# A two-layer graph network on one core: sums of the first graph layer on VectorE, expert rows by gathers, and a ring of five expert pairs

## The chip, the core and the metric

The kernel runs on one core of a Trainium2 chip. A core has five engines that run their own instruction streams and wait for each other by semaphores: TensorE (PE, matrix products, with its weight loads as PEld), VectorE (DVE), ScalarE (ACT), GpSimd (POOL) and SyncE (SP). SP, ACT and POOL also issue DMA transfers, which 16 DMA engines carry between device memory and the core's SBUF. PE writes its products into PSUM. The metric is the device time of one execution in microseconds.

## The reference

The input is a graph of 625 nodes with 256 features and 20625 edges, sorted by destination. There are two layers of the same build: a graph part and an attention part, added to `x`, then a mixture of experts, added to `x`.

```python
xn = _layernorm(x, axis=-1)
x = x + _L0_gnn_ref(xn, src, dst, edge_type_8, ...) + _L0_mix_ref(xn[None], ...)[0]
x = x + _L0_ffn_ref(_layernorm(x, axis=-1)[None], ...)[0]      # 8 experts, top 2, hidden 1024
xn = _layernorm(x, axis=-1)
x = x + _L1_gnn_ref(xn, edge_weight1, ...) + _L1_mix_ref(xn[None], ...)[0]
x = x + _L1_ffn_ref(_layernorm(x, axis=-1)[None], ...)[0]      # 64 experts, top 2, hidden 512
```

`_L0_gnn_ref` sums `H[src, etypes]` by destination, where `H` is built from four basis matrices with eight relation types. `_L0_mix_ref` is linear attention with two layernorms around a feed-forward part of width 1024. `_L1_gnn_ref` takes for each destination a sum, a weighted sum and a maximum of its neighbours' 128-wide rows. In both mixtures each node goes to two experts, so 1250 rows pass through the experts in all.

## The kernel before

The nodes stand in five tiles of 125 rows. The stages follow each other, each written out for every engine.

**First graph layer** (38 to 348 us in the profiled run). The edges go in 55 groups (`EG`) of three columns of 125. For a group DVE makes three one-hots of the sources (`one_hot`, L1884), a one-hot of the destinations in a window of 16 nodes, and the product of this window with 13 coefficients per edge (`weighted`; tensor-tensor operations all have the helper's line L1612). PE multiplies them (`window_sums`, L948, 15 products into PSUM), ACT copies the sums to SBUF (`keep_sums`, L1439), and POOL adds them into the matrix `adj5` at the window's place with three instructions of 400, 320 and 320 elements (`add_sums`, L647 to L653). Lists called `order` weave in the attention's pieces on each engine between groups: at group 24 DVE does the first layernorm, at 48 the second.

**First experts** (348 to 560). After a layernorm and a router, DVE counts a row number for each node and expert (`rowf`, L2043, copied into `put`). ACT has filled `xs` (4 MB of device memory) with zeros, POOL scatters the 1250 rows there with ten instructions (`dispatch`, L671), and ACT reads blocks of 128 rows of one expert back. PE then adds the experts' bias (`expert_bias`, L1032) and counts degrees and their prefix sums for the second layer (L1114, L1120), and begins the blocks, of which there are at least 14 (`NFULL`). A block is: transpose (`turn_block`, L1076), scaling by DVE (`keep_block`, L2061), hidden product (L1088), result product (L1099), copy by DVE (`keep_y`, L2070). SP loads both weights of a block, two blocks ahead: W1 when the hidden product two blocks back is done, W2 when the result is. Results go to `fys`, and after the last block POOL gathers them (`fetch`, L677) and DVE adds them (`add_results`, L2110).

**Second graph layer** (560 to 825). 41 blocks of 512 edges: PE selects the rows of a block by a one-hot of the sources (L1223, 15 products) or POOL gathers them (L706) and PE transposes them (L1230); this alternates by pairs of blocks. DVE scans a running maximum (L2298) that restarts at flags, which SP loads from `new_node` into three buffers; PE, ACT and SP turn and store the runs (`rtab`). The attention and, at the end, the weighing of sums are woven in.

**Second experts** (825 to 1086). After layernorm, router and `dispatch` again, 32 pairs of experts with 64 rows each are computed (`hidden`, L1335, and `result`, L1358). Their weights, 1024 KB for W1 (SP) and for W2 (POOL) of a pair, go through a ring of three buffers; the first three pairs are loaded ahead, the third one at about 800 us. At 1054 the fetch and the last additions follow.

## Time and profile before

| | us |
|---|---|
| runs: median (lowest, highest) | 1082.61 (1081.18, 1084.16) |
| profiled execution, its own time | 1087.43 |
| its span in the trace | 1085.7 |
| PE, DVE, POOL, ACT busy | 731.7, 504.2, 336.3, 181.0 |

All times within the kernel are those of the profiled execution and count from its span's start. The busy time of an engine is summed over stages that have different limits, so the stages are to be read one by one. The mean granted clock of PE was 0.839 of full speed.

### The profile page before, as it was taken

The page shows a single profiled execution, that of the slowest core. Times are in us where ns is not written, and L with a number is a line of the kernel's source. Part 1 is how long each engine was busy: PE and PEld are TensorE (multiplying, and loading weights), DVE is VectorE, ACT ScalarE, POOL GpSimd, SP SyncE. Part 2 cuts the span into 40 slices and gives each one's busy share as a digit, 9 for nine tenths or more (in the row PEclk, how much of TensorE's full clock was granted, in tenths as well). Part 3 has the DMA queues.
Part 4 walks back from the last instruction along what each step waited for, and adds up shares of the span by engine and source line. Part 5 has one row for each costly group of instructions (what it writes and reads, how often), then busy time and mean ns, then how long its engine had stood idle before and what let it go on. Part 6 is the DMA issues. An engine that isn't in the chain of part 4 may idle for free.

```text
span 1085.7 us, 11873 instructions
## 1 busy us (share of the span) xinstructions
PE 731.7 (67%) x4099; PEld 529.6 (49%) x4099; DVE 504.2 (46%) x1062; ACT 181.0 (17%) x355; POOL 336.3 (31%) x340
## 2 busy tenths in 40 slices
PE   2467663989987488888318788777332388888770
PEld 2344553868776487777306455433222244444430
DVE  7449999376752611111233356488366422222211
ACT  1112212224221003222100021111100011111110
POOL 3236655577651120000313525363200411111113
PEclk9989876989999559999757989888655589999995
DMA  3420500000000246777641345464220179999952
GB/s 115 109 83 8 191 1 1 1 1 1 2 1 2 72 140 213 261 266 261 176 123 31 84 117 135 119 162 129 82 78 1 48 276 414 411 413 412 413 217 72
DMA packets 102288, 153.16 MB, mean 141 GB/s; under 512 B 12826, under 2 KB 78128, under 8 KB 102221
## 3 DMA queue, kind: packets, MB, share of 16 engines
q1 hardware_dynamic: 67814, 94.18, 26.0%
q0 software_dynamic: 15968, 41.15, 10.8%
q10 hardware_dynamic: 18438, 16.97, 4.7%
q8 instruction: 37, 0.61, 0.2%
q14 instruction: 31, 0.25, 0.1%
HBM read 127.45 MB, written 24.78 MB: 140 GB/s over the span
## 4 chain that ended last, share of the span: by engine, by line
PE 42%; DVE 24%; DMA 17%; issue 4%; POOL 3%; ACT 1%; DVEq 1%; SPq 0%; ACTq 0%; POOLq 0%
DMA big<-xs 10%; PE ps L1223 6%; PE ps L1088 4%; DVE big L1884 4%; PE ps L903 4%; DVE big L1612 4%; PE ps L1099 4%; PE ps L948 3%; DVE ya L1612 3%; PE ps L1335 3%; DMA arena<-in_L_ffn_W_dram 2%; PE ps L790 2%; PE ps L1358 2%; DVE arena L2298 2%; PE ps L889 2%
## 5 line engine op out<-in xcount | busy, mean ns | idle before, releaser
L948 PE MATMUL ps<-big 125*128 125x208 bf16 x825 | 97.6, 280 | 39.4 <-DVE big L1612 30.5
L948 PEld LDWEIGHTS ps<-big 125*128 125x128 bf16 x825 | 83.7, 109 | 57.2 <-DVE big L1612 36.1
L1223 PE MATMUL ps<-arena,early 125*128 125x512 bf16 (+1 forms) x315 | 79.8, 414 | 20.5 <-DVE arena L2298 15.2
L1884 DVE TENSOR_SCALAR big<-iota,srcf 125x640 bf16<-125x640 f16 x165 | 78.8, 533 | 2.0
L2298 DVE TENSOR_TENSOR_SCAN arena<-arena,ps 128x512 f32<-128x512 bf16 (+1 forms) x41 | 51.6, 1258 | 57.6 <-PE ps L1240 29.4
L1612 DVE TENSOR_TENSOR big<-ps,b1cols 128x512 f32<-128x512 f32 x32 | 22.1, 691 | 119.7 <-PE ps L1344 119.7
L722 POOL DMA_DIRECT2D arena<-in_L_ffn_W_dram x29 | 20.5, 706 | 155.0 <-PE ps L1358 155.0
L1088 PE MATMUL ps<-big,arena 128*128 128x128 f32 x448 | 55.9, 285 | 17.9 <-DVE big L2061 11.4
L647 POOL TENSOR_TENSOR arena<-arena,picks 125x400 f32 x28 | 37.2, 1330 | 89.2 <-ACT picks L1439 87.4
L1335 PE MATMUL ps<-arena,big 128*64 128x512 f32 x256 | 64.5, 626 | 0.2 <-DVE big L2385 0.2
L706 POOL DMA_INDIRECT lwo<-btab,srcs x40 | 39.5, 988 | 80.6 <-issue 50.5
L1088 PEld LDWEIGHTS ps<-big,arena 128*128 128x128 f32 x448 | 53.4, 199 | 21.2 <-issue 14.3
L1223 PEld LDWEIGHTS ps<-arena,early 125*128 125x128 bf16 x315 | 32.8, 108 | 61.9 <-issue 18.8
L1358 PE MATMUL ps<-arena,big 128*64 128x256 f32 x512 | 61.7, 384 | 1.3 <-issue 1.3
L671 POOL DMA_INDIRECT xs<-xn,put x20 | 24.1, 1204 | 115.1 <-DVE put L2369 67.1
L1612 DVE TENSOR_TENSOR big<-big 125x624 bf16<-125x624 bf16 (+2 forms) x63 | 58.2, 924 | 0.2
L903 PE MATMUL ps<-arena,xn 125*128 125x250 f32 (+1 forms) x240 | 50.7, 361 | 5.5 <-ACT tmpf L1429 4.2
L1358 PEld LDWEIGHTS ps<-arena,big 128*64 128x64 f32 x512 | 37.5, 139 | 33.9 <-issue 20.5
L740 PE MATMUL ps<-ident,xn 125*128 125x125 f32 x30 | 7.0, 419 | 68.1 <-DVE xn L1656 68.1
L2070 DVE COPY big<-ps 128x256 f32<-128x256 f32 x14 | 5.9, 425 | 100.9 <-PE ps L1099 100.9
L706 POOL DMA_INDIRECT kphi<-btab,srcs x40 | 40.9, 1023 | 37.2 <-PE ps L1230 26.2
L677 POOL DMA_INDIRECT ya<-fys,get x5 | 6.6, 1326 | 143.0 <-issue 143.0
(345 smaller groups left out, 1345.0 us busy)
## 6 DMA issues: line engine op xcount, KB each, us to landing
arena<-in_L_ffn_W_dram SPq DMA_DIRECT2D x63, 1024.0 KB, 9.1
arena<-in_L_ffn_W_dram POOLq DMA_DIRECT2D x29, 1024.0 KB, 11.1
rtab<-arena SPq DMA_DIRECT2D x40, 256.0 KB, 3.0
big<-xs ACTq DMA_DIRECT2D x46, 128.0 KB, 10.8
arena<-new_node SPq DMA_DIRECT2D x40, 128.0 KB, 4.2
xs<-zerob ACTq DMA_DIRECT2D x4, 1024.0 KB, 8.5
ys<-big ACTq DMA_DIRECT2D x32, 128.0 KB, 9.7
arena<-src_list SPq DMA_DIRECT2D x10, 250.0 KB
```

What stands on the lines that cost most here:

```text
L647: pool.tensor_tensor(adj5[:, 0:5, :, win], adj5[:, 0:5, :, win], rows_of(g, 0, 5), ALU.add).then_inc(flush_step, 1)
L706: pool.indirect_dma_start(fetched[i % 2][:, j, :], None, btab.ap(), bass.IndirectOffsetOnAxis(ap=srcs[:, 8 * d + j:8 * d + j + 1].bitcast( ...
L903: m = pe.matmul(ps[:, 6, 0:(t1 - t0) * TP], xn[:, s, c * 128:(c + 1) * 128], adj5[:, b, s, t0 * TP:t1 * TP], start=(s == 0), stop=(s == NT ...
L948: m = pe.matmul(psflat[:, at:at + KC * WIN], ohs[:, s, u, t * TP:t * TP + 128], weighted[:, s, u].rearrange("p k n -> p (k n)"), start=fir ...
L1088: m = pe.matmul(ps[:, 2 + 2 * (c % 2) + h, m_ * 128:(m_ + 1) * 128], fw1[:, c % 2, k, (4 * h + m_) * 128:(4 * h + m_ + 1) * 128], fxT[:, c ...
L1099: m = pe.matmul(ps[:, 6 + c % 2, 0:D], fh[:, c % 2, k, :], fw2[:, c % 2, k, :], start=(k == 0), stop=(k == 7))
L1223: m = pe.matmul(ps[:, 6 + b % 2, 0:n], split[:, t, k, :], onehot[:, i % 2, t, (b % 2) * MB:(b % 2) * MB + n], start=(k == 0 and t == 0), s ...
L1335: m = pe.matmul(ps[64 * e:64 * e + 64, 2 + s % 2, :], xeT[:, s % 2, k, 64 * e:64 * e + 64], ew[:, s % 3, 0, e, k * H1:(k + 1) * H1], start ...
L1358: m = pe.matmul(ps[64 * e:64 * e + 64, 6 + s % 2, 0:D], hact[:, s % 2, k, 64 * e:64 * e + 64], ew[:, s % 3, 1, e, k * D:(k + 1) * D], star ...
L1612: return v.tensor_tensor(out, p, q, op)
L1884: return v.tensor_scalar(ohs[:, s, u, :], iota16[0:EP, :], col, None, ALU.is_equal)
L2298: v.tensor_tensor_scan(runs[:, b % 2, 0:n], arep[:, b % 3, 0:n], ps[:, 6 + b % 2, 0:n], runs[:, (b - 1) % 2, MB - 1:MB] if b else -3e38, A ...
```

## The change

In the first graph layer DVE adds the sums itself, straight from PSUM; POOL's adds and ACT's copies are gone. ACT instead writes the 13 coefficients of each edge out 16 times as bf16 (`expand`), so that DVE's multiply reads them contiguously. The window one-hots of five groups are made at once (`OW`). The two layernorms are cut into pieces that stand at groups 24 to 27 and 48 to 52.

The rows of the experts are gathered in place of scattered: SP stores the normed rows (`xn_rows`), `place` turns the row numbers into a list of nodes for each block (`spots`: comparisons on DVE, ten products on PE, one copy), and POOL gathers 128 rows for each block or pair straight into SBUF. The zero filling is gone, but for a small part (`zero_rest`).

In the blocks SP loads W1 and POOL loads W2 (from the third block on); the order on PE is hidden, transpose of the next, result of the previous, and DVE scales the next block before it copies the previous result. The experts' biases and the degree counts follow the blocks. The blocks of edges alternate one by one between one-hot and gather, flags have four buffers, and SP stores runs two blocks late. The ring holds five pairs.

```diff
@@ DVE, first graph layer (narrow_groups) @@
-                        weigh_window(wide_step, s, dstw[:, g * GC:(g + 1) * GC])
-                        for u in range(GC):
-                            one_hot(s, u, srcf[:, g * GC + u:g * GC + u + 1])
-                        dve.wait_ge(coef_out, min(g * GC // (2 * CU) + 1, 6))
-                        spread_window(s, slice(g * GC, (g + 1) * GC)).then_inc(e_oh, 1)
...
+                    f, s = g - 2, g % 2
+                    if f >= 0:
+                        sums = psflat[0:TP, s * 1536:s * 1536 + NT * TCOL].rearrange("p (t n) -> p t n", t=NT)
+                        low = dve.value_load(winlow[0:1, f:f + 1], min_val=0, max_val=N - 1)
+                        win = bass.ds(low, WIN)
+                        dve.wait_ge(e_used, f + 1)
+                        if f:
+                            dve.wait_ge(flushed, f)
+                        flushes.mark(tt(adj5[:, 0:5, :, win], adj5[:, 0:5, :, win], rows_of(sums, 0, 5), ALU.add))
+                    if g < EG:
+                        if g % OW == 0:
...
+                        one_hot(s, 0, srcf[:, g * GC:g * GC + 1])
+                    flushes.wait()
+                    if f >= 0:
+                        flushes.mark(tt(adj5[:, 0:4, :, win], adj5[:, 0:4, :, win], rows_of(sums, 5, 9), ALU.add))
+                    if g < EG:
+                        one_hot(s, 1, srcf[:, g * GC + 1:g * GC + 2])
+                        one_hot(s, 2, srcf[:, g * GC + 2:g * GC + 3])
+                    if f >= 0:
+                        flushes.wait()
+                        tt(adj5[:, 0:4, :, win], adj5[:, 0:4, :, win], rows_of(sums, 9, 13), ALU.add
+                           ).then_inc(flushed, 1)
+                    if g < EG:
+                        dve.wait_ge(coef_wide, g + 1)
+                        tt(weighted[:, s], ohw[:, g // OW % 2, g % OW * GC:(g % OW + 1) * GC].unsqueeze(2).to_broadcast(
+                            [EP, GC, KC, WIN]), expanded[0:EP, g % 3], ALU.mult).then_inc(e_oh, 1)
...
-            order += [(48, second_norm), (EG - 1, lambda: add_part(1))]
+            order += [(48, lambda: norm_sums(22)), (49, lambda: normalised(ya, ya, last=False)),
+                      (50, lambda: scale("ln2_g")), (51, lambda: done(shift("ln2_b"))), (52, add_mixed),
+                      (EG - 1, lambda: add_part(1))]
@@ ACT @@
-                nc.scalar.copy(sums_kept[g % 2],
-                               psflat[0:TP, at:at + NT * TCOL].rearrange("p (t n) -> p t n", t=NT)[:, :, 0:KC * WIN]
-                               ).then_inc(sums_out2, 1)
+            def expand(g):
+                act.wait_ge(coef_out, min(g * GC // (2 * CU) + 1, 6))
+                if g >= 3:
+                    act.wait_ge(e_oh, g - 2)
+                nc.scalar.copy(expanded[:, g % 3], coef[:, g * GC:(g + 1) * GC, :].unsqueeze(3).to_broadcast(
+                    [EP, GC, KC, WIN])).then_inc(coef_wide, 1)
@@ PE and DVE, rows of the experts @@
+            def place(nb, count):
+
+                pe.wait_ge(spot_ready, count)
+                for i in range(2 * NT):
+                    m = pe.matmul(ps[:, 7, 0:nb], spot_row[:, i, :], spot_col[:, i, 0:nb], start=(i == 0),
+                                  stop=(i == 2 * NT - 1))
+                m.then_inc(spot_mm, 1)
...
+            def place(nb, count):
+                each = spot_f.unsqueeze(2).to_broadcast([TP, 2 * NT, nb])
+                cols = spot_col[:, :, 0:nb]
...
+                done(tt(cols, each, step128[:, 0:nb].unsqueeze(1).to_broadcast([TP, 2 * NT, nb]), ALU.is_ge))
+                done(v.tensor_reduce(spot_blk, cols, AX.X, ALU.add))
...
+                mark(tt(spot_row, iota_f[0:TP, :].unsqueeze(1).to_broadcast([TP, 2 * NT, 128]),
+                        spot_low.unsqueeze(2).to_broadcast([TP, 2 * NT, 128]), ALU.is_equal))
+                done(tt(cols, cols, who.unsqueeze(2).to_broadcast([TP, 2 * NT, nb]), ALU.mult))
...
+                dve.wait_ge(spot_mm, count)
+                v.tensor_copy(spots[:, 0:nb], ps[:, 7, 0:nb]).then_inc(spots_out, 1)
@@ SP and POOL, blocks @@
+            sp.wait_ge(norm_ready, 4)
+            sp.dma_start(node_major(xn_rows[0].ap()), xn[:, :, :]).then_inc(xn_stored, 16)
...
-                if c >= 2:
-                    sp.wait_ge(b_y, no(s, c, -1))
-                sp.dma_start(fw2[:, c % 2], f2v[bass.ds(e, 1)].rearrange("o p c h -> p (o c) h")
-                             ).then_inc(fw2_loaded[c % 2], 16)
...
+            def gather_rows(dst, n, col, sem_):
+                pool.indirect_dma_start(dst, None, xn_rows[n].ap(),
+                                        bass.IndirectOffsetOnAxis(ap=spots[:, col:col + 1], axis=0)
+                                        ).then_inc(sem_, 16)
...
+            def second_weights(b):
+                if b >= 2:
+                    e = pool.value_load(blkexp[0:1, b:b + 1], min_val=0, max_val=E0 - 1)
+                    pool.wait_ge(b_y, b - 1)
+                    pool.dma_start(fw2[:, b % 2], f2v[bass.ds(e, 1)].rearrange("o p c h -> p (o c) h")
+                                   ).then_inc(fw2_more[b % 2], 16)
+
+            def feed_blocks(b0, b1):
+                for b in range(b0, b1 + 1):
+                    if b < b1:
+                        if b >= 2:
+                            pool.wait_ge(b_xT, b - 1)
+                        gather_rows(fx[:, b % 2, :], 0, b, fx_loaded[b % 2])
+                    if b > b0:
+                        second_weights(b - 1)
@@ PE, block_step, and what follows the blocks @@
                 block_hidden(s, c)
+                if not is_last(s):
+                    turn_block(ahead(s), c + 1)
                 if c not in (0, NFULL):
                     block_result(back(s), c - 1)
-                if not is_last(s):
-                    turn_block(ahead(s), c + 1)
...
+            expert_bias(E0, b2e0)
+            pe.wait_ge(adj_ready, 5)
...
+            pe.matmul(ps[0:TP, 0, 0:NT], tri[:, :], cnt[:, :], start=True, stop=False, skip_group_check=True)
+            for s in range(NT - 1):
+                pe.matmul(ps[0:TP, 0, s + 1:NT], ones[0:TP, 0:TP], cnt[:, s:s + 1].to_broadcast([TP, NT - 1 - s]),
+                          start=False, stop=False, skip_group_check=True)
@@ SP, messages and ring @@
-                sp.dma_start(arep[:, b % 3, 0:n], row_ap(new_node.ap()[b * MB:b * MB + n])
-                             ).then_inc(arep_loaded[b % 3], 16)
+                sp.dma_start(arep[:, b % 4, 0:n], row_ap(new_node.ap()[b * MB:b * MB + n])
+                             ).then_inc(arep_loaded[b % 4], 16)
...
+                    if b >= 2:
+                        store_runs(b - 2)
...
             sp.wait_ge(c_out, 14)
-            sp.dma_start(ew[:, 2, 0], w1v[2]).then_inc(ew1_loaded[2], 16)
-            sp.dma_start(ew[:, 2, 1], w2v[2]).then_inc(ew2_loaded[2], 16)
-            for s in range(3, E1 // 2):
-                sp.wait_ge(s_h, s - 2)
-                sp.dma_start(ew[:, s % 3, 0], w1v[s]).then_inc(ew1_loaded[s % 3], 16)
+            for s in range(2, RING):
+                sp.dma_start(ew[s][0], w1v[s]).then_inc(ew1_loaded[s], 16)
+                sp.dma_start(ew[s][1], w2v[s]).then_inc(ew2_loaded[s], 16)
+            sp.wait_ge(norm_ready, 6)
+            sp.dma_start(node_major(xn_rows[1].ap()), xn[:, :, :]).then_inc(xn_stored, 16)
+            for s in range(RING, E1 // 2):
+                sp.wait_ge(s_h, s - RING + 1)
+                sp.dma_start(ew[s % RING][0], w1v[s]).then_inc(ew1_loaded[s % RING], 16)
```

On DVE, one group early in the first graph layer stands so before, with attention (L1777, L1778) behind it (L1612 is tensor-tensor, L1884 the one-hot; `ps` is PSUM, `iota_f` and `iota` are index rows):

```order
L1612 TENSOR_TENSOR big<-iota_f,dstw 125x48 [waits e_used]
L1884 TENSOR_SCALAR big<-iota,srcf 125x640 [waits slow_step]
L1884 TENSOR_SCALAR big<-iota,srcf 125x640 x2
L1612 TENSOR_TENSOR big<-big 125x624 [waits coef_out]
L1777 TENSOR_SCALAR tmpf<-ps,vecs 128x626 [waits m_mm]
L1778 TENSOR_SCALAR qphi<-ps,vecs 128x626
```

The same group after, where L1625 is tensor-tensor and L1901 the one-hot:

```order
L1908 TENSOR_LOAD winlow
L1908 ISA x2
L1625 ISA [waits flushed,e_used]
L1625 TENSOR_TENSOR arena<-arena,ps 125x25x16
L1901 TENSOR_SCALAR big<-iota,srcf 125x640
L1625 TENSOR_TENSOR arena<-arena,ps 125x20x16 [waits flush_step]
L1901 TENSOR_SCALAR big<-iota,srcf 125x640 x2
L1625 TENSOR_TENSOR arena<-arena,ps 125x20x16 [waits flush_step]
L1625 TENSOR_TENSOR big<-weights,picks 125x624 [waits coef_wide]
```

Three adds from PSUM into `arena` (`adj5`) now stand between the one-hots, behind a load of the window's offset (`winlow`) and the wait for PE's sums.

On PE, the second and third block of the first experts before (L1076 transpose, L1088 hidden, L1099 result, L1039 a filler product):

```order
L1088 MATMUL ps<-big,arena 128x128 [waits b_xT_out,fw1_loaded1]
L1088 MATMUL ps<-big,arena 128x128 x15
L1099 MATMUL ps<-arena,big 128x256 [waits b_h_out,fw2_loaded0]
L1099 MATMUL ps<-arena,big 128x256 x7
L1039 MATMUL ps<-zerob 128x1 [waits b_xT_out,fx_loaded0]
L1076 MATMUL ps<-ident,big 128x128 x2
L1088 MATMUL ps<-big,arena 128x128 [waits b_h_out,b_xT_out,fw1_loaded0]
L1088 MATMUL ps<-big,arena 128x128 x15
```

And after (L1100 transpose, L1112 hidden, L1126 result, L1063 the filler):

```order
L1112 MATMUL ps<-big,arena 128x128 [waits b_xT_out,fw1_loaded1]
L1112 MATMUL ps<-big,arena 128x128 x15
L1063 MATMUL ps<-zerob 128x1 [waits b_xT_out,fx_loaded0]
L1100 MATMUL ps<-ident,big 128x128 x2
L1126 MATMUL ps<-arena,big 128x256 [waits b_h_out,fw2_loaded0]
L1126 MATMUL ps<-arena,big 128x256 x7
L1112 MATMUL ps<-big,arena 128x128 [waits b_h_out,b_xT_out,fw1_loaded0]
L1112 MATMUL ps<-big,arena 128x128 x15
```

The transpose of the third block has moved ahead of the result of the first; the hidden product that waits for `b_xT_out` now follows the result.

On POOL, what stands between the first graph layer and the messages before:

```order
L671 DMA xs<-xn,put 5346x256 [waits put_ready,xs_zero]
L671 DMA xs<-xn,put 5346x256 x9
L435 TENSOR_LOAD nblocks [waits fy_stored1,fy_stored0]
L435 ISA x2
L436 COMPARE_AND_BRANCH
L436 UNCONDITIONAL_BRANCH [waits fy_stored1,fy_stored0]
L438 UNCONDITIONAL_BRANCH
L677 DMA ya<-fys,get 125x256 x5
```

And the beginning of the same stretch after:

```order
L657 DMA big<-xn_rows,spots 128x256 [waits spots_out,blk_ready,xn_stored,rest_zero]
L657 DMA big<-xn_rows,spots 128x256
L657 DMA big<-xn_rows,spots 128x256 [waits b_xT] x2
L672 TENSOR_LOAD blkexp
L672 ISA x2
L674 ISA [waits b_y]
L674 DMA arena<-in_L_ffn_W_dram 128x8x256
L657 DMA big<-xn_rows,spots 128x256 [waits b_xT]
```

Ten scatters became gathers, one for a block, with the loads of W2 between them in the same queue, from the third block on.

## Rows read from the trace of the kernel before

**Rows 1.** Page, section 4: the chain that ended last, by engine.
```profile
PE 42%; DVE 24%; DMA 17%; issue 4%; POOL 3%; ACT 1%; DVEq 1%; SPq 0%; ACTq 0%; POOLq 0%
```

**Rows 2.** Stretches: length; busy PE, PEld, DVE, ACT, POOL (instructions); clock, DMA share, GB/s.
```profile
82.00:176.00 94.00, 63.36 (x372) 46.76 (x373) 89.53 (x149) 22.44 (x27) 58.78 (x60) 0.82 0.18 58
176.00:186.00 10.00, 1.29 (x15) 1.05 (x12) 9.48 (x21) 3.09 (x4) 5.04 (x6) 0.66 0.00 1
403.00:527.00 124.00, 108.10 (x711) 97.54 (x711) 14.99 (x39) 33.30 (x113) 0.00 (x0) 0.98 0.66 230
717.00:767.00 50.00, 36.13 (x170) 19.10 (x170) 40.90 (x43) 7.62 (x13) 17.86 (x16) 0.82 0.48 134
817.00:868.00 51.00, 17.23 (x57) 12.99 (x57) 27.23 (x102) 1.70 (x3) 12.07 (x10) 0.53 0.10 26
895.00:1042.00 147.00, 121.55 (x754) 63.71 (x756) 39.19 (x78) 23.97 (x50) 17.57 (x26) 0.99 1.03 412
```

**Rows 3.** Timeline, first graph layer: start, us, engine, line, operation.
```profile
60.28 1.21 DVE L1612 TENSOR_TENSOR x<-x,ps 125x1024 f32<-125x1024 f32 x1
...
65.97 0.41 DVE L1612 TENSOR_TENSOR x<-x,ps 125x256 f32<-125x256 f32 x1
...
73.05 1.91 POOL L650 TENSOR_TENSOR arena<-arena,picks 125x320 f32 x1
...
78.45 0.98 DVE L1884 TENSOR_SCALAR big<-iota,srcf 125x640 bf16<-125x640 f16 x3
...
79.35 0.80 DVE L1612 TENSOR_TENSOR big<-big 125x624 bf16<-125x624 bf16 x1
...
99.58 0.20 DVE L1612 TENSOR_TENSOR big<-iota_f,dstw 125x48 bf16<-125x48 f32 x1
...
99.82 1.64 DVE L1884 TENSOR_SCALAR big<-iota,srcf 125x640 bf16<-125x640 f16 x3
...
101.38 1.41 DVE L1612 TENSOR_TENSOR big<-big 125x624 bf16<-125x624 bf16 x1
```

**Rows 4.** Chain of waits around the first block of experts, in order of time.
```profile
372.87 0.21 DVE rowf L2043
...
382.33 10.67 PE ps L1114 x50
...
393.73 6.46 PE ps L1120 x30
...
403.01 6.18 PE ps L1088 x32
```

**Rows 5.** Timeline around two blocks; in brackets idle time before and its releaser.
```profile
454.29 0.73 DVE L2061 TENSOR_SCALAR big<-ps,vecs 128x128 f32<-128x128 f32 x2
...
455.08 3.84 PE L1088 MATMUL ps<-big,arena 128*128 128x128 f32 x32 [1.15 <-DVE big L2061]
...
458.75 3.62 PE L1099 MATMUL ps<-arena,big 128*128 128x256 f32 x16
...
463.87 3.83 PE L1088 MATMUL ps<-big,arena 128*128 128x128 f32 x32 [1.21 <-DVE big L2061]
```

**Rows 6.** Timeline at the fetch of the first experts' results.
```profile
549.79 2.06 DVE L2110 SCALAR_TENSOR_TENSOR x<-ya,gate,x 125x256 f32<-125x256 f32 x5 [11.34 <-DMA ya<-fys,get]
```

**Rows 7.** Waits in the messages: us in total, times, longest.
```profile
DVE arena L2298 <- DMA arena<-new_node: 14.0, 6, 4.1
```

**Rows 8.** Timeline ahead of the second experts.
```profile
848.15 0.17 DVE L2360 SCALAR_TENSOR_TENSOR rowf<-picks,slotf 125x10 f32<-125x10 f32 x1
...
871.52 3.68 PE L1335 MATMUL ps<-arena,big 128*64 128x512 f32 x8 [0.22 <-DVE big L2385]
```

**Rows 9.** DMA issues, whole run: KB each, median us from issue to landing.
```profile
arena<-in_L_ffn_W_dram SPq DMA_DIRECT2D x63, 1024.0 KB, 9.1
...
arena<-in_L_ffn_W_dram POOLq DMA_DIRECT2D x29, 1024.0 KB, 11.1
...
xs<-xn,put POOLq DMA_INDIRECT x20, 3.8
```

398 lines of the change are left out of this document (191 added, 207 removed).

## The prediction

> **What bounds the kernel now.** I read the chain of the page first [rows 1]: PE carries 42% of it, DVE 24%, DMA 17%. No engine is the bound throughout, so I went on by stages, with the table of stretches [rows 2]. The reader is to see four kinds there. In 82–176 DVE is busy 89.53 of 94 us: it sets the pace of the first graph layer. In 403–527, the first expert layer, PE is busy 108.10 of 124 us and the DMA share is 0.66. In 717–767, messages with weighing, nothing is full: DVE 40.90, PE 36.13 of 50 us. In 895–1042, the second expert layer, the DMA share is 1.03 at 412 GB/s: the weights are the bound. In 176–186 and 817–868 chains of short steps run while DMA has a share of 0.00 and 0.10. Then I read the single instructions where the change touches these stages.
>
> **The change part by part.** Durations are those of the profiled run: 1087.43 us, 4.8 us (0.4%) above the median of 1082.61. The sum is made against the former and moved to the latter.
>
> *1. First graph layer.* Now a group costs DVE 0.20 + 1.64 + 1.41 = 3.25 us (window one-hot, three one-hots, multiply) while POOL adds, but 0.98 and 0.80 for the last two at 78.45, where POOL does nothing [rows 3]. The change takes POOL's adds away, so the short durations should hold; but DVE gets the adds. For an add that reads PSUM the two rows of 1024 and 256 elements (1.21 and 0.41 us) give 0.14 us and 1.04 ns an element [rows 3]: 0.56 for the first add (400 elements), 0.47 for the two others (320). The five-group window one-hot (240 elements) is 0.39, 0.08 a group. The multiply reads two contiguous bf16 operands besides the broadcast window; its cost lies between 0.80, today's row, and 0.33, what one 640-element bf16 one-hot takes (0.98 over three) [rows 3]. I take 0.55, in the middle. The group is then 1.50 + 0.98 + 0.55 + 0.08 = 3.11 us, 0.14 less; with 0.33 it is 2.89, with 0.80 and 0.2 for loading the window's offset 3.56. POOL's 60 adds in 82–176 [rows 2] are 20 groups: −2.8 us (−7 to +6).
> The Trainium skill, "VectorE: DVE Perf Modes", section "The perf-mode tier table", says that a tensor_tensor of bf16 operands in SBUF runs at two elements a cycle and one with any PSUM operand at one. By it the multiply would take 0.14 + 0.33 = 0.47 us and the term be −4.4; no multiply of the trace shows that rate (0.80 for 624 elements is about one element in 1.06 ns, with 0.14 off).
> Ahead of 82 us DVE waits for PE, and its added 1.1 us (3.11 against 0.20 + 0.98 + 0.80) lies ahead of the one-hots PE waits for: +4 for these some five groups (0 to +6). The norm in pieces lets groups pass between its steps: in 176–186 PE does 1.29 of 10 us [rows 2] while one norm holds DVE. I take −5 of the 8.7 idle (0 to −8.7); the second norm I count at nothing. ScalarE's widening runs two groups ahead on an engine that is busy 22.44 of 94 us [rows 2] and loses a copy for it: nothing. Together −4 (−15 to +12).
>
> *2. The way to the first block.* The row numbers are ready at 372.87 + 0.21 = 373.1 and the first block's product starts at 403.01 [rows 4]. Between them lie the scatter, the expert bias and the degree products. After: copies 0.5, then the steps of `place`, of which the large one (1280 elements) costs 0.14 + 1.33 = 1.47 by the slope above and seven of 170 elements or fewer at most 0.32 each, 3.6 in all: 377.2. Ten f32 products pass PE in two passes each; 10.67/50 = 0.213 a pass [rows 4] makes 4.3: 381.7 with the handover. The copy is 0.2, and a gather of 128 rows I take as a scatter of 125, 3.8 [rows 9]: 385.9. Transposes, scaling 0.73 [rows 5] and handovers take 1.6: 387.5. So −15.5; at twice the gather's time −11.7. The first W1 is issued as now, lands 9.1 us later [rows 9], about 382, so it holds nobody. SP is held ahead of it by the store of the normed rows, whose wait ends before the router runs. POOL waits for the spots with only gathers and W2 loads behind it. I take −15.
>
> *3. The blocks.* The period is 463.87 − 455.08 = 8.79 us, with 1.15 of PE idle before a hidden product, for scaling by DVE (L2061), which stands behind the copy of the last result [rows 5]. After, the result product (3.62) is issued between the transpose and the hidden product, and DVE scales first: the 0.73 lies under it. PE's idle is 124 − 108.10 = 15.9 us in 14 blocks [rows 2]; I leave 0.25 a block: −12.5. Cover: W2 of block b may be loaded once result b−2 is done and is read by result b, with hidden b, result b−1 and hidden b+1 between, 3.84 + 3.62 + 3.84 = 11.3 us [rows 5], against 9.1 to land from SP and 11.1 from POOL [rows 9]. The DMA work (2 × 1024 KB of weights and 2 × 128 KB of rows) is 2.36 MB per 7.7 us, 306 GB/s, below the 412 reached elsewhere [rows 2]. Range 0 to −15.
>
> *4. Bias and degrees behind the blocks.* The degree products (10.67) and prefix (6.46 now, a third after) [rows 4] with the bias ahead of them take about 21 us of PE and DVE handovers. From 527, the blocks' end, the first add of fetched rows comes at 549.79, after 11.34 us of idle for the gather [rows 6]: 22.8 us hide them. I count nothing; without that cover they would cost what sticks out, up to +3. The second bias lies in the last fetch in the same way.
>
> *5. Messages.* Blocks now come as two one-hot, two gathered; DVE's scan waits for two long products in a row, then PE waits. Alternating evens this. If DVE became the bound of 717–767 it would save 9.1 us [rows 2]; I take −6. Flags cost DVE 14.0 us of waits [rows 7]; a fourth buffer and stores that no longer hold SP should end most, but PE or the attention chain is often late next: −2. Together −8 (−2 to −15).
>
> *6. The way to the second experts.* The row numbers are ready at 848.15 + 0.17 and hidden 0 starts at 871.52 [rows 8]. After: `place` with 320-element steps 4.8 (853.1), products 4.5 with handovers, copy 0.2, gather 3.8, transposes and copy 1.6: 863.2. −8.2 (−4.4 to −9.5).
>
> *7. Ring of five.* A pair's weights are 2 × 1024 KB = 2.10 MB, at 412 GB/s 5.1 us [rows 2, 9]. Pairs 3 and 4 now come ahead of 868, in a stretch with 26 GB/s: −10.2, since the later stretch is bound by bytes (0 to −12).
>
> Sum: −4 − 15 − 12.5 − 8 − 8.2 − 10.2 = −57.9. Profiled 1029.5; on the median **1025**.
>
> **Rivals.**
> *A. POOL's queue.* Gather b+1 stands behind the 1 MB of W2 of b−1 in one queue and must land before transpose b+1, 11.3 us after that W2's release. For it: W2's 11.1 plus the gather's own issue (1.2 of its 3.8, estimated) is 12.3 and more. Against: 11.1 was measured with DMA full, here it has room. If it sticks, 1.4 us in 12 blocks: +17, 1042.
> The Trainium skill, "DMA: Bandwidth & Descriptors", section "SWDGE vs HWDGE vs iDMA", says that all GpSimd transfers share one software queue and the DMA engines switch between queues by turns. That would keep gather behind W2 but not behind SP's W1; no row before has both in POOL's queue together.
> *B. DVE bounds the first layer more.* The multiply stays at 0.80 and the strided adds take 0.7 each: 0.2 × 3 + 0.25 more a group, less the 0.14, in 20 to 30 groups, +14 to +21 beside my −2.8: about 1044.
> *C. The ring gives nothing* (PE or a late first load sets the last stage): +10, 1035. Against: DMA share 1.03.
> *D. The other side.* The window adds run on DVE as on POOL where both worked, 1.91 for 320 elements at 73.05 [rows 3]. Three adds of 1.4 more than I count in 20 groups are +86: slower, 1110. It decides from 0.97 us more an add (57.9/60), 1.44 in place of 0.47. For it: only that row; against it: a PSUM operand and a silent POOL.
>
> **How the numbers follow.** Forecast 0.65 (its own range 1010 to 1037: the blocks' and the messages' bounds), A 0.12, B 0.10, C 0.08, D 0.05. The low end, 1004, is the forecast with −15 in the first layer and −15 in the messages (1007) and a little for the blocks; the high end, 1050, takes in A, B and C. About 0.3% (3.2 us) is what a measurement can tell from no change. Only D ends above it, and little can fall between: faster 0.93, same 0.02, slower 0.05.
>
> **What would show it.** Right: DVE multiply near 0.55 or less and adds near 0.5; hidden 0 about 15 us sooner after the row numbers; blocks 7.6 to 8.0 us apart; PE busy while the fetch lands; a scan never waiting for flags; DMA at its 412 GB/s to the end of a shorter last stage. Wrong: PE in the blocks waiting for a gather (A); DVE full with a group over 3.5 us (B, D); DMA below 400 GB/s in the last stage (C).

## The result and the profile after

The changed kernel takes 1020.62 us, the median of four runs (1017.88 to 1021.98), against 1083.15 for the kernel before on the same chip. The ratio is 0.9422 with a 95% interval of 0.9397 to 0.9446. The profiled execution took 1021.2 us with a span of 1019.3, 66.4 us shorter than the span before.

Where it came from is read at landmarks that both timelines have (instruction starts and ends; the difference of two neighbouring landmarks is a stage):

| stage | before, us | after, us | forecast | measured |
|---|---|---|---|---|
| start to row numbers ready (first graph layer, router) | 373.07 | 366.18 | −4 | −6.9 |
| row numbers to the first hidden product of the blocks | 29.94 | 15.89 | −15 | −14.0 |
| blocks, to the end of the last result's copy | 124.41 | 106.38 | −12.5 | −18.0 |
| last copy to the layernorm's statistics (fetch) | 32.98 | 32.51 | 0 | −0.5 |
| statistics to the second row numbers (messages in it) | 287.92 | 272.08 | −8 | −15.8 |
| row numbers to the first hidden product of the pairs | 23.20 | 15.20 | −8.2 | −8.0 |
| pairs, to the end of the span | 214.18 | 211.06 | −10.2 | −3.1 |

The total was forecast within 5 us, but three terms were mis-sized: the blocks and the messages gave more, the ring much less. That the errors cancel in part is luck: the terms that gave more than forecast did so by 16.7 us together, those that gave less by 8.3, of which the ring has 7.1. The stages add up to 66.3 us where the medians differ by 62.5, because the profiled execution of the kernel before took 4.3 us more than its median and that of the changed kernel 0.6. In which stage the difference of 3.7 lies can't be told.

The chain that ended last, by engine; its answer to before is [rows 1]:

```profile
PE 48%; DVE 21%; DMA 14%; issue 4%; POOL 3%; ACT 1%; DVEq 1%; POOLq 0%; SPq 0%; ACTq 0%
```

PE's share has risen by 6 points and DMA's fallen by 3; of the 14, the gathers of rows hold 10.8.

Stretches of the kernel after, columns as in [rows 2]:

```profile
82.00:165.00 83.00, 58.04 (x329) 42.61 (x327) 71.79 (x170) 15.49 (x26) 0.00 (x0) 0.81 0.05 15
176.00:186.00 10.00, 6.51 (x34) 5.41 (x35) 7.97 (x28) 1.42 (x3) 0.00 (x0) 0.53 0.01 2
382.00:488.00 106.00, 104.78 (x711) 98.25 (x711) 15.00 (x39) 33.23 (x113) 21.93 (x24) 0.98 0.80 269
830.00:960.00 130.00, 110.50 (x686) 57.51 (x682) 33.58 (x68) 22.05 (x46) 38.66 (x46) 0.97 1.03 411
```

DVE now has 11 us of room in 82–165, where it had 4.5 in 94. Around the first norm (176–186) PE does 6.51 of 10 us, where it did 1.29. The blocks are full of PE work: 104.78 of 106 us. The weights of the pairs still move at 411 GB/s.

Timeline of one group of the first graph layer on DVE; it answers to [rows 3]:

```profile
119.49 0.56 DVE L1625 TENSOR_TENSOR arena<-arena,ps 125x400 f32 x1
...
120.29 0.38 DVE L1901 TENSOR_SCALAR big<-iota,srcf 125x640 bf16<-125x640 f16 x1
120.59 0.48 DVE L1625 TENSOR_TENSOR arena<-arena,ps 125x320 f32 x1
...
121.97 0.47 DVE L1625 TENSOR_TENSOR big<-weights,picks 125x624 bf16<-125x624 bf16 x1
```

Left out are the window one-hots of five groups, two one-hots and the third add. The adds take 0.56 and 0.48 (forecast 0.56 and 0.47), the multiply 0.47. The prediction's estimate by the rate in the Trainium skill, "VectorE: DVE Perf Modes", section "The perf-mode tier table" (two elements a cycle for bf16 operands in SBUF), was 0.47 for the multiply. The trace agrees with 0.47, and my 0.55 between two rows was too long.

The chain of waits around the first block; it answers to [rows 4]. L1038 is `place`:

```profile
370.07 4.46 PE ps L1038 x20
375.73 4.39 DMA big<-xn_rows,spots
382.07 6.10 PE ps L1112 x32
```

The products were forecast at 4.3, the gather at 3.8. Timeline of one block; it answers to [rows 5]:

```profile
437.36 3.62 PE L1126 MATMUL ps<-arena,big 128*128 128x256 f32 x16
...
437.99 0.73 DVE L2120 TENSOR_SCALAR big<-ps,vecs 128x128 f32<-128x128 f32 x2 [3.86 <-PE ps L1100]
...
440.81 3.73 PE L1112 MATMUL ps<-big,arena 128*128 128x128 f32 x32
...
444.66 0.60 PE L1126 MATMUL ps<-arena,big 128*128 128x256 f32 x2
```

The scaling lies wholly under the result product, and no PE row has idle time in brackets. From one result product to the next it is 7.30 us, where it was 8.79 from hidden to hidden.

Timeline at the fetch, which answers to [rows 6]; L2190 is the last step of the degree counts:

```profile
515.17 0.17 DVE L2190 CAST ends<-nt 125x5 uint32<-125x5 f32 x1
515.38 2.07 DVE L2156 SCALAR_TENSOR_TENSOR x<-ya,gate,x 125x256 f32<-125x256 f32 x5
518.85 2.07 DVE L2156 SCALAR_TENSOR_TENSOR x<-yb,gate,x 125x256 f32<-125x256 f32 x5 [1.41 <-DMA yb<-fys,get]
```

The counts end just as the first add starts, later than the first add came before (27 us behind the last copy in place of 22.4), but the second add still waits for its rows: the fetch sets the end, and the counts cost nothing.

The scan's largest wait in the messages, which answers to [rows 7]; the row of the flags (`new_node`) is gone:

```profile
DVE arena L2359 <- PE ps L1272: 35.2, 13, 6.1
```

DMA issues, which answer to [rows 9]:

```profile
arena<-in_L_ffn_W_dram POOLq DMA_DIRECT2D x39, 1024.0 KB, 15.7
...
ys<-big ACTq DMA_DIRECT2D x32, 128.0 KB, 7.2
...
big<-xn_rows,spots POOLq DMA_INDIRECT x46, 13.5
```

A gather of 128 rows, 4.39 us in the chain above, has a median of 13.5. The waits and then the chain of the pairs tell where, after the answer to [rows 8] in the timeline (row numbers, first hidden product):

```profile
792.87 0.17 DVE L2420 SCALAR_TENSOR_TENSOR rowf<-picks,slotf 125x10 f32<-125x10 f32 x1
...
808.24 1.12 PE L1367 MATMUL ps<-arena,big 128*64 128x512 f32 x2
```

```profile
PE ps L1356 <- DMA big<-xn_rows,spots: 25.5, 20, 4.3
```

```profile
804.38 3.19 DMA big<-xn_rows,spots
...
829.55 14.34 DMA big<-xn_rows,spots
...
849.39 19.90 DMA big<-xn_rows,spots
```

The first gather takes 3.19 us. Later PE waits 20 times for rows, which need 14 to 20 us in this chain, behind 1 MB of W2 in POOL's queue. The last W2 is issued at 965.0 and lands 10.3 us later, at 975.3, which is 167.1 us after the first hidden product (174.8 before): the ring did give 7.7 of its 10.2. But the last result then ends 12.2 us later, at 987.5, where it was 7.3. The waits have left PE with two hidden and three result products to compute; before, it had just begun the last hidden product when the last weights landed.

### The profile page after: what moved, and what is told of

Its sections match the earlier page's. It is cut to its first block, busy times and chain, and to the rows that moved or that the text cites. A ratio compares the mean times of both kernels' runs of the same rounds, so it can differ in the third digit from the quotient of the medians.

```text
span 1019.3 us, 11888 instructions
## 1 busy us (share of the span) xinstructions
PE 725.0 (71%) x4119; PEld 529.6 (52%) x4119; DVE 503.1 (49%) x1199; ACT 161.3 (16%) x355; POOL 197.3 (19%) x211
## 4 chain that ended last, share of the span: by engine, by line
PE 48%; DVE 21%; DMA 14%; issue 4%; POOL 3%; ACT 1%; DVEq 1%; POOLq 0%; SPq 0%; ACTq 0%
DMA big<-xn_rows,spots 11%; PE ps L1256 5%; PE ps L1112 5%; PE ps L1126 5%; PE ps L919 4%; DVE arena L1625 4%; PE ps L964 4%; PE ps L806 3%; PE ps L1367 3%; PE ps L1390 2%; DVE big L1901 2%; DVE ya L1625 2%; DVE arena L2359 2%; PE ps L930 2%; PE ps L905 2%
## 5 line engine op out<-in xcount | busy, mean ns | idle before, releaser
L657 POOL DMA_INDIRECT big<-xn_rows,spots x46 | 45.1, 981 | 462.7 <-DVE spots L2032 440.2
L1625 DVE TENSOR_TENSOR arena<-arena,ps 125x400 f32 x165 | 84.1, 510 | 80.9 <-PE ps L964 70.3
L964 PE MATMUL ps<-big 125*128 125x208 bf16 x825 | 99.1, 283 | 23.5 <-DVE big L1625 16.3
L1256 PE MATMUL ps<-arena,early 125*128 125x512 bf16 (+1 forms) x315 | 76.0, 398 | 21.3 <-DVE arena L2359 16.4
L1625 DVE TENSOR_TENSOR big<-ps,b1cols 128x512 f32<-128x512 f32 x32 | 22.1, 692 | 118.9 <-PE ps L1376 118.9
L1367 PE MATMUL ps<-arena,big 128*64 128x512 f32 x256 | 68.3, 658 | 0.0
L1901 DVE TENSOR_SCALAR big<-iota,srcf 125x640 bf16<-125x640 f16 x165 | 57.8, 379 | 0.0
L1112 PE MATMUL ps<-big,arena 128*128 128x128 f32 x448 | 54.7, 282 | 2.3 <-DVE big L2120 2.3
L1112 PEld LDWEIGHTS ps<-big,arena 128*128 128x128 f32 x448 | 54.4, 199 | 3.5 <-issue 2.9
L1470 ACT COPY picks<-big 125x624 bf16<-125x624 bf16 x55 | 38.0, 707 | 88.4 <-DVE big L1625 87.9
L1126 PE MATMUL ps<-arena,big 128*128 128x256 f32 x224 | 50.5, 379 | 0.0
L919 PEld LDWEIGHTS ps<-arena,xn 125*128 125x128 f32 x240 | 40.9, 198 | 14.8 <-ACT tmpf L1461 9.0
L716 POOL DMA_INDIRECT kphi<-btab,srcs x40 | 41.2, 1030 | 34.1 <-PE ps L1262 23.5
L1568 ACT COPY arena<-ps 128x512 f32<-128x512 f32 (+2 forms) x42 | 23.5, 570 | 133.5 <-PE ps L1272 90.8
L1126 PEld LDWEIGHTS ps<-arena,big 128*128 128x128 f32 x224 | 41.5, 190 | 5.2
```

Of the source, the lines that this page charges most:

```text
L657: pool.indirect_dma_start(dst, None, xn_rows[n].ap(), bass.IndirectOffsetOnAxis(ap=spots[:, col:col + 1], axis=0)).then_inc(sem_, 16)
L716: pool.indirect_dma_start(fetched[i % 2][:, 4 * h + j, :], None, btab.ap(), bass.IndirectOffsetOnAxis(ap=srcs[:, c:c + 1].bitcast(U32), ax ...
L919: m = pe.matmul(ps[:, 6, 0:(t1 - t0) * TP], xn[:, s, c * 128:(c + 1) * 128], adj5[:, b, s, t0 * TP:t1 * TP], start=(s == 0), stop=(s == NT ...
L964: m = pe.matmul(psflat[:, at:at + KC * WIN], ohs[:, s, u, t * TP:t * TP + 128], weighted[:, s, u].rearrange("p k n -> p (k n)"), start=fir ...
L1112: m = pe.matmul(ps[:, 2 + 2 * (c % 2) + h, m_ * 128:(m_ + 1) * 128], fw1[:, c % 2, k, (4 * h + m_) * 128:(4 * h + m_ + 1) * 128], fxT[:, c ...
L1126: m = pe.matmul(ps[:, 6 + c % 2, 0:D], fh[:, c % 2, k, :], fw2[:, c % 2, k, :], start=(k == 0), stop=(k == 7))
```

## Experiments

All but the last are the changed kernel with one edit, the last is sp_w2 with one more. Differences are between medians, against 1020.6; the kernel before, timed beside each group of runs, took 1083.1 to 1083.9, so that the groups differ by less than 1 us. A stage's difference is read at the landmarks of the table, in one profiled execution of each kernel. The edits are cut to the lines that matter, those of the first graph layer partly put in words.

### The first graph layer

**first_old**: the sums as before, norms in pieces kept.

```diff
-  DVE: adds from PSUM between the one-hots; multiply reads `expanded`; window one-hots by five groups
+  DVE: weigh_window, three one-hots, spread_window (coefficients by broadcast)
-  ACT: expand(g + 2)
+  ACT: keep_sums(g)
+  POOL: add_sums(g), three adds a group
```

> The sums of the first graph layer made as before (ScalarE copies them, POOL adds them, the multiply reads strided coefficients, one window one-hot a group); the norms stay in pieces, all else as changed. Theory (the adds on DVE are worth it because POOL's adds lengthened DVE's one-hots and multiplies): in the stretch where DVE is near full a group goes back from about 3.0 to 3.25 us, 20 groups, +5, less the early groups' 1: +2 to +6, 1023 to 1027, the row numbers ready 2 to 6 us later, one-hots near 0.55 and the multiply near 1.4 us while POOL adds. Rival (the 6.9 us won in this stage come from the norms in pieces): 0 within 3 us, 1018 to 1023.

1019.45 us, ratio 0.9412 (0.9380 to 0.9445): −1.2, no difference that can be told. The row numbers come 1.2 us later. The rival stands: without the move of the sums the stage keeps 5.6 of its 6.9 us. Timeline of DVE, then of POOL, at the same place:

```profile
121.45 1.06 DVE L1652 TENSOR_TENSOR big<-iota_f,dstw 125x48 bf16<-125x48 f32 x1
...
127.20 0.20 DVE L1652 TENSOR_TENSOR big<-iota_f,dstw 125x48 bf16<-125x48 f32 x1
```

```profile
121.11 1.34 POOL L665 TENSOR_TENSOR arena<-arena,picks 125x400 f32 x1 [0.24 <-POOL arena L671]
```

So the mechanism is real: beside POOL's adds a window one-hot takes 1.06 us in place of 0.20. The Trainium skill, "SBUF — State Buffer", section "SBUF: two separate sides", calls the port that the two engines share a lock held for a whole instruction. The trace agrees: the one-hot of 1.06 us ends at 122.51, right behind POOL's add at 122.45. But the adds cost DVE as much as the lock did. DVE's groups by form over the layer, first of first_old, then of the changed kernel (busy us, mean ns, idle before):

```profile
L1927 DVE TENSOR_SCALAR big<-iota,srcf 125x640 bf16<-125x640 f16 x159 | 84.9, 589 | 1.9
L1652 DVE TENSOR_TENSOR big<-big 125x624 bf16<-125x624 bf16 x53 | 57.2, 1079 | 0.0
L1652 DVE TENSOR_TENSOR big<-iota_f,dstw 125x48 bf16<-125x48 f32 x53 | 17.2, 325 | 58.3 <-PE ps L992 57.9
```

```profile
L1901 DVE TENSOR_SCALAR big<-iota,srcf 125x640 bf16<-125x640 f16 x159 | 55.8, 379 | 0.0
L1625 DVE TENSOR_TENSOR arena<-arena,ps 125x320 f32 x110 | 52.7, 479 | 0.1
L1625 DVE TENSOR_TENSOR arena<-arena,ps 125x400 f32 x55 | 31.4, 570 | 80.8 <-PE ps L964 70.3 <-issue 3.7 <-DVE xT L1625 3.4
L1625 DVE TENSOR_TENSOR big<-weights,picks 125x624 bf16<-125x624 bf16 x53 | 25.1, 474 | 0.0
```

159.3 us of DVE with POOL's help against 169.0 without (the window one-hots' 4.0 added to the four rows). Over the whole layer DVE has more to do after the change, and it waits more for PE's sums (70.3 us in place of 57.9).

**coef_strided**: only the widening undone.

```diff
-  ACT: expand(g + 2)
-  tt(weighted[:, s], ohw[...], expanded[0:EP, g % 3], ALU.mult)
+  tt(weighted[:, s], ohw[...], coef[:, g * GC:(g + 1) * GC, :].unsqueeze(3).to_broadcast(...), ALU.mult)
```

> Only the widened coefficients undone: DVE multiplies the window one-hots by coefficients read with a broadcast, ScalarE widens nothing; DVE keeps the adds. Theory: the multiply goes from 0.47 back to 0.80 us (the row of before with POOL silent), and 20 to 30 groups are set by DVE: +6 to +10, 1027 to 1031. Rival (DVE is busy 71.8 of 83 us there and has room): the 0.33 us a group lies in its idle time, 0 to +3, 1020 to 1024.

1031.01 us, ratio 0.9510 (0.9485 to 0.9535): +10.4, the theory's upper end. The multiply's group by form:

```profile
L1621 DVE TENSOR_TENSOR big<-weights,big 125x624 bf16<-125x624 bf16 x53 | 42.4, 800 | 0.0
```

0.800 in place of 0.474 us is 17.3 us over 53 groups, of which the stage shows 10.0. The adds on DVE without the widening would thus lose some 10 us to POOL's adds: the contiguous bf16 operand is what makes the move come out even. The fourth combination, the widened coefficients with the adds left on POOL, was not run; it may beat both.

**norm_whole**: both layernorms in one piece, at groups 24 and 48.

```diff
-  (24, norm_sums), (25, normalised), (26, scale), (27, first_shift)
+  (24, norm_sums), (24, normalised), (24, scale), (24, first_shift)     # and so at 48
```

> The two layernorms in the first graph layer made in one piece again, at groups 24 and 48; all else as changed. Theory: PE stands still while a norm holds DVE, +5 (0 to 8.7), 1021 to 1029, with a stretch of some 8 us in which PE does little. Rival: the pieces only spread the same DVE work over other groups, which DVE sets anyway: 0 within 2, 1019 to 1023.

1024.13 us, ratio 0.9440 (0.9415 to 0.9465): +3.5, the stage +2.6. The intervals overlap, so the total is just about what a measurement tells; the trace says more. A stretch, and PE's and DVE's timeline:

```profile
176.00:186.00 10.00, 2.78 (x15) 2.10 (x15) 8.71 (x24) 1.42 (x3) 0.00 (x0) 0.50 0.01 2
```

```profile
187.58 2.78 PE L964 MATMUL ps<-big 125*128 125x208 bf16 x15 [8.29 <-DVE big L1625]
...
292.39 1.72 DVE L1660 BATCH_NORM_STATS2 stats<-ya 125x6 f32<-125x256 f32 x5
```

The last row is the start of the second norm; it is 285.75 in the changed kernel and 292.49 before. The first norm begins at 176.37 in norm_whole, 176.53 in the changed kernel and 175.58 before. So the first norm in one piece costs 6.6 us by group 48, by PE's 8.29 of idle time, and with it the time is that of before: up to there the pieces are the whole gain. But from the second norm's start to the row numbers norm_whole takes 76.4 us, the changed kernel 80.4 (80.6 before; 79.0 to 81.0 in the other runs, which have the norms in pieces too): the second norm in pieces gives 4.0 back. The first in pieces and the second whole should then be some 4 us faster; that was not run.

### The blocks

**old_order**: hidden, result, transpose of the next, on PE; DVE copies before it scales.

```diff
                 block_hidden(s, c)
-                if not is_last(s):
-                    turn_block(ahead(s), c + 1)
                 if c not in (0, NFULL):
                     block_result(back(s), c - 1)
+                if not is_last(s):
+                    turn_block(ahead(s), c + 1)
```

> The changed kernel, but in the blocks of the first experts PE issues the result of the previous block ahead of the transpose of the next, and VectorE copies the result ahead of scaling, as before; W2 still comes from POOL. Theory: the order is what took PE's gaps away, 1.15 us in 13 blocks: +15, about 1035.5, period 8.5 to 8.8 us. Rival: the gaps went because SP no longer holds W1 behind W2, and the order matters little: below 1026.

1037.16 us, ratio 0.9576 (0.9543 to 0.9608): +16.5; the blocks take 123.82 us, as before (124.41). Timeline of one block:

```profile
441.23 0.42 DVE L2129 COPY big<-ps 128x256 f32<-128x256 f32 x1 [7.39 <-PE ps L1126]
441.82 0.73 DVE L2120 TENSOR_SCALAR big<-ps,vecs 128x128 f32<-128x128 f32 x2 [0.16 <-issue]
...
442.68 0.48 PE L1112 MATMUL ps<-big,arena 128*128 128x128 f32 x2 [1.21 <-DVE big L2120]
```

Copy, scaling and hidden product stand one behind the other, with 1.21 of PE idle in the brackets. Undoing the order of PE and VectorE alone takes the whole gain away.

**w2_sp**: W2 of the blocks back behind W1 in SP's stream.

```diff
+                if c >= 2:
+                    sp.wait_ge(b_y, no(s, c, -1))
+                sp.dma_start(fw2[:, c % 2], f2v[bass.ds(e, 1)]...).then_inc(fw2_loaded[c % 2], 16)
-                    if b > b0:
-                        second_weights(b - 1)          # POOL
```

> The changed kernel, but SP loads both weights of each block, W2 behind W1 as before; the new order on PE stays. Theory (SP's queue): W1 of block b+1 can only be issued when W2 of block b is, after result b-2, and is read 7.3 us later less 1.5 for two issues; landing takes 7 to 9 us, so PE waits 1 to 3 us in each of 11 blocks: +11 to +33, 1032 to 1054, and the period goes to 8.5 to 10 us. Rival (the prediction's reading, that only the order matters and the loads have slack): 1020 to 1023.

1034.22 us, ratio 0.9536 (0.9501 to 0.9571): +13.6, the blocks 13.5 longer. The wait on PE:

```profile
PE ps L1111 <- DMA arena<-in_L_ffn_W_dram: 9.2, 9, 2.0
```

SP waits for a result before it issues W2, and the next W1 stands behind that wait. The waits for weights are 9.2 of the 13.5; PE's busy time in the blocks is also 4.2 longer (108.97 against 104.78), as in the other kernels where PE stops in most blocks. The order gains fully only as long as W2 comes from another stream. Against the 124.41 of before, the new order alone gives 4.6 us (w2_sp), the new queue alone 0.6 (old_order), both together 18.0: both steps are needed.

**bias_ahead**: the bias and the degree counts ahead of the blocks again.

```diff
             place(NBLK, 1)
+            expert_bias(E0, b2e0)       # and the degree and prefix products, with DVE's part of them
             run_blocks(0, NFULL)
-            expert_bias(E0, b2e0)
```

> The experts' bias and the degree counts of the first experts back ahead of the first block (behind the placing of the rows), all else as changed. Theory: they take some 21 us of PE and DVE handovers, of which the 5 us of the gather hide a part, and the wait for the last fetch stays as long: +16 (13 to 21), 1034 to 1042, hidden 0 as much later. Rival (they stuck out behind the blocks, since the first add of fetched rows came 27.4 us after the last copy in place of 22.8): part is given back there, +8 to +12, 1029 to 1033.

1039.03 us, ratio 0.9580 (0.9554 to 0.9605): +18.4. The first hidden product comes 18.3 us later (34.22 behind the row numbers), and from the last copy to the statistics it is 32.44 us against 32.51. Nothing is given back there: the fetch sets that stretch with or without the counts, and the rival falls. With the bias ahead in both, the way to the first block is 34.22 us against 29.94 before, and the transfers of the rows lie behind the bias and the counts in both. So at the first experts the gathers by themselves give nothing; they count once the bias and the counts are out of the way. What scatters would take then was not run, but at the second experts the trace of the kernel before shows it:

```profile
PE ps L1324 <- DMA big<-xs: 10.4, 1, 10.4
```

PE had done the second bias by 860 and then waited 10.4 us for the rows, behind ten scatters issued one after another from 850.7 to 865.5. There the bias held nobody, and the way of 23.20 us with scatters became 15.20 with gathers.

### The messages

**pairs**: blocks of edges alternate by pairs again, four flag buffers kept.

```diff
-                    b = 4 * i + 2 * h
+                    b = 4 * i + h
```

> The changed kernel, but blocks of edges alternate between one-hot and gather by pairs, as before; the four flag buffers and the late stores stay. Theory of the prediction: evening out is the larger part of the 13.9 us that the messages lost, +6: about 1026.5. Rival (flags): the flag waits were the larger part, 14.0 us of waits before and none now: +0 to +3.

1028.77 us, ratio 0.9494 (0.9480 to 0.9509): +8.2, the stage +6.7.

**flags3**: three flag buffers and runs stored at once, alternation kept.

```diff
-                    if b + 4 < NMB:
+                    if b + 3 < NMB:
                         sp.wait_ge(run_step, b + 1)
...
-                    if b >= 2:
-                        store_runs(b - 2)
+                    store_runs(b)
```

> The changed kernel, but flags have three buffers and SP stores the runs of a block before it loads the next flags, as before; blocks still alternate one by one. Theory of the prediction: flags are the smaller part, +2, 1022.5. Rival (flags): DVE waits for flags again, some 14 us, of which most is on the path: +8 to +14, 1028 to 1034.

1028.09 us, ratio 0.9490 (0.9476 to 0.9505): +7.5, at the lower edge of the rival's range, but the profiled execution's stage only +4.0; this execution was the fastest of the four, 4.2 us below the median. The wait is back:

```profile
DVE arena L2356 <- DMA arena<-new_node: 10.9, 5, 3.3
```

It is more than the 2 that I had: a third to two thirds of the waits reach the end. How much the third buffer and the late stores cost each was not separated.

### The ring and the queues

**ring3**: a ring of three pairs.

```diff
-EW_AT = ((0, 2048), (4096, 6144), (8192, 10240), (12288, 14336), (16384, 19584))
+EW_AT = ((0, 2048), (4096, 6144), (8192, 10240))
```

> The changed kernel with three expert pairs in the ring in place of five. Bytes (the step of the prediction): two pairs more are loaded in the last stage, 10.2 us at 412 GB/s: about 1031. Rival 1 (the ring brings what the stage shows, 2.9 us between the traces of before and after): about 1023.5. Rival 2 (rows come late): with three buffers each W2 is released later, and the rows of the next pair stand behind it with 9 us less room: PE waits for rows in most pairs, and the time goes beyond the bytes, 1035 or more.

1068.57 us, ratio 0.9861 (0.9816 to 0.9907): +48. A stretch, and two steps of the chain of waits:

```profile
860.00:1000.00 140.00, 108.74 (x600) 53.26 (x598) 30.05 (x60) 19.15 (x40) 34.42 (x40) 0.87 0.94 332
```

```profile
904.11 2.56 PE ps L1390 x16
908.01 7.15 DMA big<-xn_rows,spots
```

This is not the price of bytes, since the weights move at 332 GB/s, not 411. POOL's stream has W2's wait for a result ahead of each gather: the result ends at 906.7, the rows are issued at 908.0 and land 7.15 us later, while PE has one pair of cover. PE's waits for rows:

```profile
PE ps L1356 <- DMA big<-xn_rows,spots: 50.9, 23, 4.2
```

**act_w2**: W2 of the later pairs on ACT's queue, behind the result's copy there.

```diff
-                pool.wait_ge(s_y, s - RING + 1)
-                pool.dma_start(ew[s % RING][1], w2v[s])...
+                if s + RING < E1 // 2:                 # in ACT's keep_result(s), from the sixth pair on
+                    act.dma_start(ew[s % RING][1], w2v[s + RING])...
```

> The changed kernel, but ScalarE's queue loads W2 of the expert pairs from the sixth on, so that POOL's queue holds only the gathers of rows. Theory (rows come late): in the changed kernel PE waits for gathered rows that stand behind 1 MB of W2 in POOL's queue, and has four pairs left to compute when the last weights have landed, at 973.5, with the last result at 987.5. Without it that tail of 14 us falls to the 9 us of the kernel before: about 1015.5 against 1020.6 us, and PE waits for weights, not for rows. Rival (bytes): the stage is as long as its bytes take at 411 GB/s, whichever queue carries them, and the tail is of the same length: 1019 to 1022 us.

1021.48 us, ratio 0.9418 (0.9390 to 0.9445): +0.9, no change. Its DMA issues and two waits:

```profile
ys<-big ACTq DMA_DIRECT2D x32, 128.0 KB, 15.6
```

```profile
ACT big L1598 <- DMA ys<-big: 89.4, 21, 5.8
```

```profile
PE ps L1372 <- ACT big L1588: 23.5, 14, 2.6
```

Rows land 6.0 us after issue now, but the stores of results stand behind W2 in ACT's queue, 15.6 us where they took 7.2, and PE waits for ACT in place of the rows (23.5 us). It is the same fault in another queue. The time lies in the rival's range, but bytes do not set it: sp_w2, next, moves the same bytes in less time. (The 973.5, 14 and 9 us of this expectation and the next are 975.3, 12.2 and 7.3 by the landing of the last W2, as above.)

**sp_w2**: both weights of a pair on SP; POOL only gathers, ACT only stores.

```diff
                 sp.dma_start(ew[s % RING][0], w1v[s]).then_inc(ew1_loaded[s % RING], 16)
+                sp.wait_ge(s_y, s - RING + 1)
+                sp.dma_start(ew[s % RING][1], w2v[s]).then_inc(ew2_more[s % RING], 16)
```

> The changed kernel, but SP loads W1 and W2 of the expert pairs from the sixth on, one behind the other; POOL's queue then holds only gathers of rows and ScalarE's only stores of results. Theory (a small transfer behind 1 MB): in the changed kernel the rows stand behind W2, in act_w2 the stores do, and both leave PE four pairs to compute after the last weights. With neither behind a weight the tail from the last weights to the last result falls from 14 us to about 9: 1015 to 1016.5 us, rows landing in 4 to 7 us, stores in less than 10. Rival (the tail belongs to a full ring): with five pairs loaded PE always has four left at the end, 1019 to 1022. Rival 2: one queue for all weights moves less than 411 GB/s, or W1 is held behind W2: slower than 1024.

1016.40 us (1014.72 to 1017.19), ratio 0.9377 (0.9365 to 0.9390): −4.2, faster than both kernels. Its waits of PE in the pairs, and its DMA issues:

```profile
PE ps L1365 <- DMA arena<-in_L_ffn_W_dram: 23.0, 21, 1.5
...
PE ps L1354 <- DMA big<-xn_rows,spots: 0.5, 1, 0.5
```

```profile
big<-xn_rows,spots POOLq DMA_INDIRECT x46, 5.7
```

PE now waits for weights and not for rows, which land in 5.7 us under a DMA share of 1.03. The last weights land at 976.3, and the last result ends 5.1 us later, where it was 12.2: with the ring of five kept the long tail is gone, and the first rival falls. By the Trainium skill, "DMA: Bandwidth & Descriptors", section "SWDGE vs HWDGE vs iDMA", all transfers of GpSimd share one software queue, and the DMA engines serve the queues by turns. The trace agrees: rows take 13.5 us (median) behind W2 in POOL's queue, and 5.7 us when the weights come from SP.

**ring3_sp**: sp_w2 with the ring of three.

```diff
 # sp_w2, and
-EW_AT = ((0, 2048), (4096, 6144), (8192, 10240), (12288, 14336), (16384, 19584))
+EW_AT = ((0, 2048), (4096, 6144), (8192, 10240))
```

> The same with three expert pairs in the ring in place of five. Theory (in ring3 the rows behind W2 cost nearly all of the 48 us, the ring itself 10): about 10 us above sp_w2, 1025 to 1031, with DMA near 411 GB/s again. Rival (three buffers starve PE whatever the queue): 1045 or more, with DMA at 330 to 360 GB/s as in ring3.

1026.67 us, ratio 0.9471 (0.9457 to 0.9486): 10.3 above sp_w2, in the stage too. That is the forecast's 10.2: two pairs of 2.10 MB at 412 GB/s. Against the kernel before, the stage of sp_w2 (206.0 us) is 8.1 shorter; the rest of the 10.2 was not traced.

## Why the prediction was right, and which steps were not

*First graph layer (−4, measured −6.9).* The sum was near, partly by luck; its parts were not. The move of the sums was forecast at −2.8 + 4 = +1.2; undoing it changes the time by −1.2 and the stage by +1.2, so it is worth nothing that can be told. The early groups cost about 1 us (the first norm begins at 176.53, 175.58 before), not 4. The first norm in pieces was forecast at −5 and gave 6.6. The second, "I count at nothing", costs 4.0 against one piece, and another 4.2 are won behind group 48 (80.6 before, 76.4 in norm_whole). Part of these 4.2 can be read: the three big steps of a whole second norm took 2.45, 4.21 and 2.23 us before, beside POOL's adds, and 1.70, 3.02 and 1.49 in norm_whole, 2.7 less. The rest stays open.

*The way to the first block (−15, −14.0)* and *to the second experts (−8.2, −8.0)*: right by their steps; the gathers took 4.39 and 3.19 where I had 3.8. The 8.0 are the gathers' alone. The 14.0 are not: with the bias and the counts still ahead the gathers win nothing there (bias_ahead), and the moved bias without the gathers was not run.

*The blocks (−12.5, −18.0).* The mechanism was right, as old_order shows; the mis-sized step is "I leave 0.25 a block". PE is idle 1.2 us in 106, so nothing was left; without it the term is −15.9, and the blocks come 7.30 us apart, below the 7.6 to 8.0 that I had. PE's busy time fell from 108.10 to 104.78 besides, which I had not counted. It goes with the stops: over the same products it is 108.01 in old_order and 108.97 in w2_sp, where PE stops in most blocks, and 104.7 to 104.8 in pairs and flags3, where it does not. Why a stop makes the busy time longer is not shown. Rival A did not come here: PE has no wait for a gather in the blocks. (Its own terms, 12.3 less 11.3, give 1.0 a block and +12, not 1.4 and +17.) w2_sp shows the opposite danger, the one that the change avoids by moving W2 to POOL.

*Bias and degrees (0, −0.5)*: right, and bias_ahead shows that moving them took 18 us off the way to the first block, more than the whole 14.0. The forecast gave the removed work no price of its own.

*Messages (−8, −15.8).* The alternation was sized about right (−6; 6.7 to 8.2), the flags were not (−2; 4.0 to 7.5): I let another wait take most of their place, and it did not. By the stages 6.7 + 4.0 leave 5.1 unexplained, by the medians nearly nothing. The profile of flags3 is that of its fastest execution, and the profiled execution of the kernel before took 4.3 us more than its median; both could make the stages leave more than there is. Which of the two holds can't be told from one profile each.

*Ring (−10.2, −3.1).* This step failed: "the later stretch is bound by bytes". The bytes did move 7.7 us earlier, and ring3_sp shows 10.3 for the ring itself. But the gathers that the change put into POOL's queue made PE wait for rows, and the end of the last weights was no longer the end of the work. It is rival A's mechanism, which I had looked for in the blocks and not here, where the DMA engines are full (share 1.03, not 0.80). sp_w2 takes it out and wins 4.2 us, 5.0 in the stage.

Rival B's strided multiply would have cost what coef_strided shows, 10 us, had the widening not come with it. Rival D falls by the adds' 0.48 us against the 1.91 on which it rested. Rival C's sum (about +7 on the ring's term) came true, by A's cause and not by its own.

## What to carry to other kernels

A small transfer that someone waits for does not belong in a queue, or behind a wait in a stream, that carries 1 MB weights: it cost 4.2 us here, 42 with a ring of three (1068.57 against 1026.67), and moving the weights into another queue with small transfers only moves the wait. Work moved from a helper engine to take its contention away must be cheaper than the contention; sum both over the stage before calling it a gain: here 159.3 us of VectorE with the helper against 169.0 without. Undo a long change part by part: here the order of two products in the blocks is worth 16 us, and the sums on VectorE, which its title names first, nothing that can be told.
